# Three node stages of a two-layer graph network, each rewritten as one pipeline over node blocks

### Which function is being tuned?

```python
def reference(x, src, dst, edge_attr_16, edge_attr_4, edge_attr_64, ...):
    # attention layer
    s_n, v_n = _equiv_layernorm(s, v, gamma_s, beta_s, gamma_v)      # per node
    msg_s = (s_n @ Ws_src)[src] + (s_n @ Ws_dst)[dst]                # node tables, then edges
    ...
    agg = jax.ops.segment_sum(alpha * h, dst, num_segments=n)        # edges
    out = node + jnp.concatenate([agg_s @ Wps, jnp.einsum('ncx,cd->ndx', agg_v, Wpv).reshape(n, CV * 3)], axis=-1)
    ...
    # convolution layer
    si_s, si_v = _irreps_linear(s_in, v_in, si_w0, si_w1)            # per node
    h_s, h_v = _irreps_linear(s_in, v_in, lin1_w0, lin1_w1)          # node table
    ...
    agg = jax.ops.segment_sum(edge_x, edge_dst, num_segments=n)      # edges
    scal = jnp.concatenate([a0, a3], axis=1) @ lin2_w0 * (MUL0 + MUL1) ** (-0.5)
    vec = jnp.einsum('nui,uv->nvi', jnp.concatenate([a1, a2], axis=1), lin2_w1) * (MUL0 + MUL1) ** (-0.5)
    return s_skip + conv_out / 10.0

    x = _layernorm(x + attention(x, ...))
    x = _layernorm(x + convolution(x, ...))
```

### What does the change do?

The norms are cut into chunks of mostly seven blocks, and their instructions stand between the maps of other blocks in VectorE's program. Transposes read the node and sum arrays directly, without the copied row block. In the input stage the loads are split, the constants that only the edge loops need come later, the squares of the edge vectors go to GpSimd, and two matmuls write one PSUM tile that one copy takes. In the middle stage the update and the table map run in one pipeline, the second 14 blocks behind the first; ScalarE writes the table rows, and GpSimd clears the sums of the convolution. The last stage uses three transposes and three matmuls for a block instead of four and four, and stores each chunk by itself. Buffers have moved: the sums of the attention also hold scratch of the edge loops, and the nodes are loaded once.

```diff
...
+            with ExitStack() as upper:
+                g["alpha"] = upper.enter_context(nc.sbuf_tensor("alpha", [P, SCANT, H], F32))
+                attention_edges(nc, g)
+                segment_softmax(nc, g)
+                attention_aggregate(nc, g)
+            g["agg1"] = mid.enter_context(nc.sbuf_tensor("agg1", [P, BLOCKS, 384], F32))
             attention_output(nc, g)
-        with ExitStack() as mid:
-            g["agg"] = mid.enter_context(nc.sbuf_tensor("agg1", [P, BLOCKS, 384], F32))
             conv_edges(nc, g)
             conv_output(nc, g)
...
+EARLY0 = [(0, 3), (3, 7), (7, 14), (14, 21), (21, 28), (28, 35), (35, 42), (42, 49)]
+SEVENS = [(a, a + 7) for a in range(0, BLOCKS, 7)]
+LATE0 = SEVENS[:-1] + [(42, 46), (46, 49)]
+ARRIVALS = [(0, 3), (3, 7), (7, 21), (21, 49)]
...
+                sp.dma_start(pack[:, 0:FIRSTW], io["pack"][:, 0:FIRSTW]).then_inc(early, 16)
+                sp.dma_start(sdst[:, :], io["sdst"]).then_inc(early, 16)
+                sp.dma_start(pack[:, FIRSTW:PACKW], io["pack"][:, FIRSTW:PACKW]).then_inc(late, 16)
+                sp.dma_start(yraw[:, :, :], io["yall"]).then_inc(y_in, 16)
+                for c, (a, z) in enumerate(EARLY0):
+                    cut = (a + z + 1) // 2
+                    for lo, hi in ((a, cut), (cut, z)):
+                        sp.wait_ge(evicted, hi)
+                        for o in range(2):
+                            sp.dma_start(rows[o][:, lo:hi, :], out[c % 2][:, lo - a:hi - a, o * C:(o + 1) * C])\
+                                .then_inc(stored[c % 2], 16)
...
+                for (lo, hi), arrived in zip(ARRIVALS, x_in):
+                    act.dma_start(nodes[:, lo:hi, :], io["x"][:, lo:hi, :]).then_inc(arrived, 16)
...
+                for c, (a, z) in enumerate(EARLY0):
+                    for b in range(a, z):
+                        act.wait_ge(turned, b + 1)
+                        wait(act, mapped, b - 3)
+                        act.activation(feat[b % 4][0:CS, 0, :], b_t[b % 2][0:CS, 0:P], ACT.Identity,
+                                       bias=w("beta_s"), scale=w("gamma_s"))
+                        act.activation(feat[b % 4][0:V3, 1, :], b_t[b % 2][0:V3, P:2 * P], ACT.Identity,
+                                       scale=w("gamma_v")).then_inc(kept, 1)
+                        if b == z - 2 and c + 1 < len(EARLY0):
+                            root(c + 1)
...
+                pool.tensor_tensor(ysq[:, :, :], yraw[:, :, 1:4], yraw[:, :, 1:4], ALU.mult).then_inc(squared, 1)
...
+                def norm(c, p):
+
...
+                    if p:
+                        dve.wait_ge(phase, 8 * c + p)
+                    if p == 0:
+                        for u, (lo, hi) in enumerate(ARRIVALS):
+                            if lo <= a < hi:
+                                dve.wait_ge(x_in[u], 16)
+                        wait(dve, phase, 8 * c)
+                        dve.tensor_reduce(mean[:, 0:n], s, AX, ALU.add)
+                        ins = dve.tensor_tensor(sq_v, v, v, ALU.mult)
+                    elif p == 1:
...
+                    elif p == 6:
+                        dve.wait_ge(rooted, c + 1)
+                        ins = dve.reciprocal(inv[:, :, 0:n], dev[:, :, 0:n])
+                    else:
+                        dve.tensor_tensor(sn, sn, inv[:, 0, 0:n].unsqueeze(2).to_broadcast([P, n, CS]), ALU.mult)
+                        ins = dve.tensor_tensor(vn, v, inv[:, 1, 0:n].unsqueeze(2).to_broadcast([P, n, V3]), ALU.mult)
+                    ins.then_inc(phase, 1)
...
+                for p in range(8):
+                    norm(0, p)
...
+                for c, (a, z) in enumerate(EARLY0):
+                    n = z - a
+                    for b in range(a, z):
+                        if c + 1 < len(EARLY0):
+                            for p in range(8 * (b - a) // n, 8 * (b - a + 1) // n):
+                                norm(c + 1, p)
...
+                        dve.wait_ge(mapped, b + 1)
+                        if b == a:
+                            wait(dve, stored[c % 2], 64 * (c // 2))
+                        dve.tensor_copy(out[c % 2][:, b - a, :], b_o[b % 4][:, 0:2 * C]).then_inc(evicted, 1)
...
+                for m in range(BLOCKS + 1):
+                    if m < BLOCKS:
+                        pe.wait_ge(phase, 8 * chunk_of[m] + 8)
+                        wait(pe, kept, m - 1)
+                        pe.transpose(b_t[m % 2][0:CS, 0:P], normed[:, m, 0:CS], w("ident"))
+                        pe.transpose(b_t[m % 2][0:V3, P:2 * P], normed[:, m, CS:C], w("ident")).then_inc(turned, 1)
+                    b = m - 1
+                    if b >= 0:
+                        both = b_o[b % 4][:, 0:2 * C].rearrange("p (o c) -> p o c", o=2)
+                        pe.wait_ge(kept, b + 1)
+                        wait(pe, evicted, b - 3)
+                        pe.matmul(both[:, :, 0:CS], feat[b % 4][0:CS, 0, :], w("ts0").rearrange("p (o c) -> p o c", o=2),
+                                  start=True, stop=True)
+                        pe.matmul(both[:, :, CS:C], feat[b % 4][0:V3, 1, :], w("tv0").rearrange("p (o c) -> p o c", o=2),
+                                  start=True, stop=True).then_inc(mapped, 1)
...
-                sp.dma_start(g["nodes"][:, :, :], io["x"]).then_inc(nodes_in, 16)
...
+    LAG = 14
...
+                pool.memset(g["agg1"][:, :, :], 0.0).then_inc(zeroed, 1)
...
+                def share(c):
+
+                    a, z = SEVENS[c]
+                    dve.tensor_scalar(den[:, a:z, :], agg[:, a:z, C:C + H], 1e-16, None, ALU.add).then_inc(shared, 1)
...
+                    ins.then_inc(shared, 1)
...
+                share(0)
+                for m in range(BLOCKS + LAG + 2):
+                    b = m - 1
+                    if 0 <= b < BLOCKS:
+                        dve.wait_ge(u_mapped, b + 1)
+                        dve.scalar_tensor_tensor(nodes[:, b, :], nodes[:, b, :], 2.0, bo_u[b % 2][:, 0:C], ALU.mult, ALU.add)\
+                            .then_inc(updated, 1)
+                    c, at = (m - 7) // 7, m % 7
+                    if 0 <= c < len(SEVENS):
+                        if at == 0:
+                            norm(c, 0)
+                            norm(c, 1)
+                        elif at == 1:
+                            norm(c, 2)
+                        elif at == 2:
+                            norm(c, 3)
+                        elif at == 3:
+                            norm(c, 4)
+                            norm(c, 5)
+                        elif at == 4:
+                            norm(c, 6)
+                        elif at == 5:
+                            norm(c, 7)
+                    b = m - LAG - 2
+                    if 0 <= b < BLOCKS:
+                        dve.wait_ge(tabled, b + 1)
+                        dve.tensor_tensor(nodes[:, b, :], nodes[:, b, :], bo_t[b % 2][:, C:2 * C], ALU.add).then_inc(added, 1)
+                    if at == 3 and m // 7 + 1 < len(SEVENS):
+                        share(m // 7 + 1)
...
+                for m in range(BLOCKS + LAG + 1):
+                    b = m
+                    if b < BLOCKS:
+                        pe.wait_ge(shared, 3 * (b // 7) + 3)
+                        wait(pe, u_kept, b - 1)
+                        pe.transpose(bt_u[b % 2][0:V3, 0:P], agg[:, b, 0:V3], w("ident"))
+                        pe.transpose(bt_u[b % 2][0:V3, P:2 * P], agg[:, b, CS:C], w("ident")).then_inc(u_turned, 1)
+                    b = m - LAG
+                    if 0 <= b < BLOCKS:
+                        pe.wait_ge(phase, 8 * (b // 7) + 8)
+                        wait(pe, t_kept, b - 1)
+                        pe.transpose(bt_t[b % 2][0:V3, 0:P], nodes[:, b, 0:V3], w("ident"))
+                        pe.transpose(bt_t[b % 2][0:V3, P:2 * P], nodes[:, b, CS:C], w("ident")).then_inc(t_turned, 1)
+                    b = m - 1
+                    if 0 <= b < BLOCKS:
+                        pe.wait_ge(u_kept, b + 1)
+                        wait(pe, updated, b - 1)
+                        pe.matmul(bo_u[b % 2][:, 0:CS], feat_u[b % 2][0:CS, 0, :], w("wps"), start=True, stop=True)
+                        pe.matmul(bo_u[b % 2][:, CS:C], feat_u[b % 2][0:V3, 1, :], w("wpv"), start=True, stop=True)\
+                            .then_inc(u_mapped, 1)
+                    b = m - LAG - 1
+                    if 0 <= b < BLOCKS:
+                        both = bo_t[b % 2][:, 0:2 * C].rearrange("p (o c) -> p o c", o=2)
+                        pe.wait_ge(t_kept, b + 1)
+                        wait(pe, added, b - 1)
+                        pe.matmul(both[:, :, 0:CS], feat_t[b % 2][0:CS, 0, :], w("ts1").rearrange("p (o c) -> p o c", o=2),
+                                  start=True, stop=True)
+                        pe.matmul(both[:, :, CS:C], feat_t[b % 2][0:V3, 1, :], w("tv1").rearrange("p (o c) -> p o c", o=2),
```

(120 more changed lines are left out.)

471 lines of the change are left out of this document (196 added, 275 removed), and 2 rows, old and new, of the table PACK.

### What does the profiler show before the change?

How to read it: one execution, slowest core, us unless ns; L and a number is a source line. 1 busy time by engine, 2 the same in 40 slices (tenths; PEclk the granted TensorE clock), 3 DMA queues, 4 the chain that set the end, 5 groups by cost and what they waited for, 6 DMA issues and landing times. The chain is left out here.

```text
span 8652.9 us, 204396 instructions
## 1 busy us (share of the span) xinstructions
PE 7203.1 (83%) x48374; PEld 5958.3 (69%) x48374; DVE 7624.6 (88%) x18883; ACT 5158.5 (60%) x17363; POOL 5527.0 (64%) x5949
## 2 busy tenths in 40 slices
PE   4799999999999999999996677756888888888885
PEld 2688888888888888888885566633555555555555
DVE  3799999999999999999998555534999999999993
ACT  1466666666666666666664211112777777777771
POOL 0677777777777777777772677702777777777750
PEclk5799999999999999999998999955999999999995
DMA  1343333333333333333331566601333333333330
GB/s 71 92 109 106 105 105 106 105 105 106 106 105 106 105 105 106 105 105 105 106 105 57 170 181 181 181 3 47 92 88 89 89 89 89 88 89 89 88 72 19
DMA packets 854921, 859.39 MB, mean 99 GB/s; under 512 B 480448, under 2 KB 637760, under 8 KB 854208
## 3 DMA queue, kind: packets, MB, share of 16 engines
q0 software_dynamic: 241920, 413.20, 19.6%
q1 hardware_dynamic: 612928, 445.36, 18.0%
HBM read 709.51 MB, written 148.44 MB: 99 GB/s over the span
## 5 line engine op out<-in xcount | busy, mean ns | idle before, releaser
L1157 POOL DMA_INDIRECT ce_node<-tab_conv,ce_idx x1808 | 1708.7, 945 | 1059.8 <-issue 654.3
L484 POOL DMA_INDIRECT ae_gsrc<-tab_src,ae_idx x1616 | 1537.2, 951 | 890.6 <-issue 449.7
L487 POOL DMA_INDIRECT ae_gdst<-tab_dst,ae_idx x1616 | 1635.6, 1012 | 541.3 <-issue 539.4
L1247 PE MATMUL psum<-ce_prod,ce_plain 128*128 128x384 f32 x3616 | 1540.5, 508 | 337.8 <-DVE ce_prod L1220 275.1
L1232 ACT ACTIVATE ce_prod<-ce_raw,ce_y 128x64 f32<-128x64 f32 x5424 | 1465.1, 333 | 0.0
L1230 ACT ACTIVATE ce_prod<-ce_raw,ce_y 128x160 f32<-128x160 f32 x1808 | 753.4, 417 | 527.9 <-DVE ce_raw L1179 527.9
L729 ACT ACTIVATE ae_second_t<-psum 128x512 f32<-128x512 f32 x1212 | 731.5, 604 | 502.2 <-PE psum L639 496.2
L1249 PEld LDWEIGHTS psum<-ce_prod,ce_plain 128*128 128x128 f32 x3616 | 688.0, 190 | 479.9 <-issue 2.1
L1247 PEld LDWEIGHTS psum<-ce_prod,ce_plain 128*128 128x128 f32 x3616 | 547.2, 191 | 484.8 <-DVE ce_plain L1208 346.1
L647 PE MATMUL psum<-pack_sb,ae_first_t 128*128 128x200 f32 x3232 | 851.8, 345 | 2.2 <-ACT ae_first_t L725 2.0
L1008 PE MATMUL psum<-ag_exval,ag_hot 128*128 128x164 f32 x3616 | 615.3, 314 | 223.9 <-issue 116.2
(11 more groups left out here) (179 smaller groups left out, 19883.6 us busy)
## 6 DMA issues: line engine op xcount, KB each, us to landing
ag_val<-h_dram SPq DMA_DIRECT2D x452, 320.0 KB, 3.2
h_dram<-ae_hout SPq DMA_DIRECT2D x404, 320.0 KB, 2.2
ce_query<-in_query SPq DMA_DIRECT2D x452, 128.0 KB
ae_rin<-in_rin SPq DMA_DIRECT2D x404, 128.0 KB
ce_node<-tab_conv,ce_idx POOLq DMA_INDIRECT x1808
ae_gsrc<-tab_src,ae_idx POOLq DMA_INDIRECT x1616
ae_gdst<-tab_dst,ae_idx POOLq DMA_INDIRECT x1616
nodes<-in_x SPq DMA_DIRECT2D x2, 3920.0 KB, 14.0
```

The lines of the kernel that those rows point to most:

```text
L484: pool.indirect_dma_start(gsrc[t.slot4][:, k, :], None, g["tab_src"], bass.IndirectOffsetOnAxis(ap=idx[t.slot4][:, k:k + 1], axis=0))\
L487: pool.indirect_dma_start(gdst[t.slot4][:, k, :], None, g["tab_dst"], bass.IndirectOffsetOnAxis(ap=idx[t.slot4][:, 4 + k:5 + k], axis=0))\
L1157: pool.indirect_dma_start(node[t.slot8][:, k, :], None, g["tab_conv"], bass.IndirectOffsetOnAxis(ap=idx[t.slot8][:, k:k + 1], axis=0))\
L1247: pe.matmul(b_a[t.slot], plain[t.slot4][:, k, :], prod[t.slot][:, k, 96:480], start=(k == 0), stop=False, skip_group_check=True)
```

### What were the times without the change?

| | us |
|---|---|
| median of three executions | 8659.92 |
| the profiled execution's own time | 8654.65 |
| its span in the profile | 8652.9 |
| input stage, until the first edge block is mapped | about 0 to 275 |
| middle stage, from the last aggregation to the first gathers of the convolution | about 5627 to 5990 |
| last stage, from the last edge step to the end | about 8428 to 8653 |

### Faster or slower?

Run time went down by 4.7%.

The kernel after takes 8255.88 us (median of four executions, 8253.02 to 8258.95) against 8659.44 us for the kernel before beside it: a ratio of 0.9533, with a 95% interval of 0.9521 to 0.9544. The profiled execution has a span of 8256.1 us against 8652.9 us, 396.8 us less.

What follows compares the result with a forecast made beforehand. The fullest engine bounds each node stage: TensorE at clock 0.50 (148 + 221 + 108 = 477 us instead of 835, clearing perhaps 8 more: 8295 us), VectorE if the clock rises (8160 us). Predicted 8240 us, range 8165 to 8320.

Steps and rivals of the forecast that it cites:

- half clock everywhere: All three node stages at clock 0.50: 477 us instead of 835, the clearing worth perhaps 8 more, giving 8295 us.
- a raised clock everywhere: Node stages with the clock lifted, VectorE's share the limit: 100 + 160 + 84 us, giving 8160 us.
- A block costs what TensorE needs at half clock: Node stages at clock 0.50: 2.3 us a block in the input stage, 1.9 + 2.3 middle, 1.9 last.
- The clock rises in part of the stages: Node stages: fuller work lifts the clock above 0.50 in some of them, for about 8240 us.
- The norms vanish behind the maps: Node stages: norms of about 58, 45 and 48 us move between the maps; a block costs only the fullest engine's work.
- The slower side: Node stages: waits between four engines at every block keep single file, stages stay at 835 us, about 8710 us; chance 0.02.

### Why was the prediction right?

The main cause of the gain: each node stage had a stretch of norm, 45 to 58 us, in which VectorE worked alone, and a loop in which every block went in single file through copy, transpose, keep, map and take. Both became one dense program, in which TensorE was busy 10.00 of 10 us in the middle stage where it had been busy 14 to 15 of 20. In the two profiled executions the three stages together lost 406.5 us (96.2 + 165.2 + 145.1), the convolution's edge loop lost another 10 that the clearing had taken from VectorE, and the other edge loops gave about 20 back, 396.8 us in all; the medians, 8255.88 and 8659.44 us, lie 403.6 us apart. The clock is not the main cause: the middle stage stayed at 0.50, and in the last stage 114.5 of the 145.1 us came even with the stage's old 96-row transposes and maps put back, in an execution whose clock was 0.50 for most of that stage.

The forecast was 8240 us, 8165 to 8320: a value between half clock everywhere (8295 us) and a raised clock everywhere (8160 us). With the clock raised in the last stage alone, as it came, the forecast's own terms give 148 + 221 + 84 us for the stages and so about 8270 us. Measured was 14 us less, and that is a balance of errors: the middle stage was 22 us and the last stage some 8 us cheaper than these terms, the input stage 5 us and the edge loops 20 us dearer. So the distance of 16 us between forecast and measurement says less about the terms than it seems.

- *A block costs what TensorE needs at half clock.* Right for the middle stage, where TensorE was full at a granted clock of 0.50, and with the two maps run one after the other instead of together the kernel took 8257.36 us, the same. The size was off: a step with both maps was put at 4.2 us, the sum of TensorE's busy times in the two loops before; it took 3.80 us (the update map of one block starts at 5640.09 us, that of the next at 5643.89). The records of one step add up to 4.9 us, so in the dense program they overlap more than they did in the loops before. The stage was forecast at 221 us and took 199.3. For the input stage the number, 148 us, is near the 152.7 us until the first gather partly by luck: TensorE began its blocks at about 13 us and not at 25, and then waited 30 us for VectorE's norms at seven chunk borders, 14.9 us of it in one hole.
- *The clock rises in part of the stages.* Right, for the last stage only (0.83 to 1.00 in most of it). Why the other two stayed at half clock was not foreseen. There the change between maps of 64 rows and taller instructions costs waits of the weight loads: with 96 rows in place of 64, zeros added, the middle stage took 121.6 us at a clock of 1.00 and the kernel 8178.98 us. The same kind of edit in the single-file loops of the kernel before, with 128 rows, gained 80 us with the clock still at 0.50. So there are two effects, shorter instructions and, in a dense program, the higher clock.
- *The norms vanish behind the maps.* Half right. With the norms of the last stage behind its maps instead of between them the kernel took 8279.14 us, 23 us more, of about 47 us of norm. VectorE is nearly full in that stage and holds the maps back by way of ScalarE, which stood 21.9 us for the norms' variances.
- *Two terms that the forecast lacked.* The squares on GpSimd held VectorE up by some 13 us, and TensorE with it: with the squares on VectorE the kernel took 8244.2 us, 11.7 less. And the aggregation of the attention, from whose loop the change takes only the load of the nodes, takes 13 us more with its softmax; putting that load back into the kernel after left its pace at about 107.8 products per 100 us, and a shift of buffers or another order of them in the kernel before left it at 109.5 or more. What slowed it stays open. The 7 us in the attention edges are scatter: the same piece took 4430.2 to 4435.6 us in four profiles of kernels with the old stages and 4430.3 to 4438.1 us in ten with the new ones.
- *The slower side*, waits at every block that keep the single file, did not come about: in the middle stage VectorE and ScalarE had slack, and TensorE waited for them 3.7 us in all.

What decides between the two levels of the clock is not settled. The middle stage differs between 0.50 and 1.00 by the height of its 64-row maps alone, and that changes both the waits of the weight loads and the rows in use. In the last stage with its old 96-row shapes TensorE was full without such waits, and in the profiled execution the clock fell to 0.50 after some 30 us; the mean clock of the others (0.966 to 0.969 against 0.964) says that there it fell later or not at all.

### What carries over to other kernels?

To price a stage that runs in single file, take the work of its fullest engine, as it will be once the copies are gone and the long vector work is cut into pieces between the blocks; run two halves of the stage apart once (here 8257.36 against 8255.88 us) to see whether that engine is really the limit. Then look at the granted clock and at the heights of TensorE's operands: padding the 64-row maps of one stage to 96 rows with zeros added no instruction and gave 77 us more. Work moved to GpSimd is free only if it does not hold VectorE: read the time of a tiny VectorE operation beside it (here 8.12 us instead of 0.17).

### What did the runs show of the hardware?

- At a granted clock of 0.50 a map of 64 rows with 128 columns took 499 ns where one of 128 rows took 421, and the map behind it 607 where 527. The first weight load of a 64-row map waited about 0.36 us behind a transpose and was not hidden, and a 96-row load right behind a 64-row map waited about 0.2 us; among instructions of 96 and 128 rows the loads were hidden. The Trainium skill's page "TensorE: Matmul & The Clock Gate" (Step-by-step: what each phase is for) says that weight loads are pulled ahead of running matmuls when row groups don't conflict or the background buffer is the target. The loads among 96 and 128 rows agree with that (one started at 5557.05 us, together with the transpose before it); why a change to or from 64 rows makes a load wait no run here shows.
- In the middle stage the granted clock was 0.50 with TensorE busy 10.00 of 10 us; the same stage with 96-row maps ran at 1.00 with TensorE busy 8.53 of 10 us.
- A VectorE operation on seven elements took 8.12 us beside a GpSimd operation that read SBUF, while beside GpSimd's clearing of 15.8 us, which only writes, VectorE's operations kept their times (0.18 us for a `tensor_scalar` on 28 elements).
